# One opening block in place of a setup block and an opening pass, with score chunks over four PSUM areas

**Trace summary.** The page is one execution under the profiler, slowest core; times in us unless marked ns, Lnnn a source line. Parts: engine busy times, 40 slices in busy tenths (PEclk is TensorE's granted clock), DMA queues, the critical chain, the costliest instruction groups (busy, mean ns, idle before and its releaser), DMA issues. The chain is left out here.

```text
span 2586.0 us, 36924 instructions
## 1 busy us (share of the span) xinstructions
PE 2509.3 (97%) x11256; PEld 1891.9 (73%) x11256; DVE 1963.2 (76%) x2621; ACT 1710.3 (66%) x2966; POOL 1367.8 (53%) x1159
## 2 busy tenths in 40 slices
PE   5999999999999999999999999999999998999998
PEld 3677777777777777777777777777777776888887
DVE  7678787878787878787878787877787774666665
ACT  4676767676767677676767676767676761555555
POOL 3466666666666666666666666656665551111111
PEclk8999999999999999999999999999999999999999
DMA  2354545454545454444545445454544444899995
GB/s 89 116 139 111 145 114 142 115 142 122 140 124 140 123 133 130 123 131 123 131 127 129 135 123 141 115 149 115 139 125 117 107 124 169 314 358 355 355 357 209
DMA packets 192316, 406.97 MB, mean 157 GB/s; under 512 B 89360, under 2 KB 93840, under 8 KB 192144
## 3 DMA queue, kind: packets, MB, share of 16 engines
q1 hardware_dynamic: 155424, 271.20, 33.1%
q0 software_dynamic: 36720, 133.71, 20.2%
HBM read 201.66 MB, written 134.22 MB: 130 GB/s over the span
## 5 line engine op out<-in xcount | busy, mean ns | idle before, releaser
L665 ACT ACTIVATE e_val<-ps_st 128x512 f32<-128x512 f32 x1024 | 594.4, 596 | 366.6 <-PE ps_st L533 364.9
L657 ACT ACTIVATE dump<-ps_scores,neg_max 128x1024 bf16<-128x1024 f32 x512 | 570.1, 1113 | 253.1 <-DVE neg_max L785 250.5
L785 DVE TENSOR_REDUCE neg_max<-ps_scores 128x1 fp32r<-128x1024 f32 x512 | 624.2, 1220 | 106.6 <-PE ps_scores L496 105.5
L941 POOL TENSOR_TENSOR e_lo<-e_val,e_hi 128x512 fp32r<-128x512 f32 x256 | 329.8, 1288 | 396.3 <-ACT e_hi L674 248.6
L562 PE MATMUL ps_oy<-e_val,g_val 128*128 128x512 f32 x1024 | 524.2, 593 | 0.0
L533 PE MATMUL ps_st<-theta,phi 97*128 97x512 f32 x1024 | 470.5, 460 | 8.3 <-PEq L977 3.7
L496 PE MATMUL ps_scores<-phi,theta 96*128 96x512 f32 x1024 | 389.5, 462 | 18.7 <-DVE g_pool L753 12.4
L936 POOL CAST e_hi<-e_val 128x512 fp32r<-128x512 f32 x384 | 263.7, 687 | 255.9 <-ACT e_val L665 146.5
L953 POOL TENSOR_TENSOR y_split<-y_val,y_split 128x1024 fp32r<-128x1024 f32 x127 | 310.9, 2448 | 90.1 <-DVE y_split L840 90.1
L923 POOL TENSOR_TENSOR x_lo<-x_raw,x_hi 128x1024 fp32r<-128x1024 f32 x126 | 313.6, 2489 | 84.8 <-ACT x_hi L632 84.8
L496 PEld LDWEIGHTS ps_scores<-phi,theta 96*128 96x128 f32 x1024 | 190.5, 192 | 161.8 <-issue 124.3
(11 more groups left out here) (183 smaller groups left out, 4775.5 us busy)
## 6 DMA issues: line engine op xcount, KB each, us to landing
x_raw<-in_xT SPq DMA_DIRECT2D x128, 512.0 KB, 5.3
x_nat<-in_xN SPq DMA_DIRECT2D x128, 512.0 KB, 5.1
y_sum<-y_val POOLq DMA_DIRECT2D x127, 512.0 KB, 5.5
y_spill<-y_val SPq DMA_DIRECT2D x127, 512.0 KB, 3.4
theta<-y_spill SPq DMA_DIRECT2D x64, 512.0 KB, 6.4
y_split<-y_spill SPq DMA_DIRECT2D x64, 512.0 KB, 6.4
out<-y_val POOLq DMA_DIRECT2D x64, 512.0 KB, 6.0
out<-x_nat POOLq DMA_DIRECT2D x64, 512.0 KB, 6.0
```

The costliest lines, as they stand in the source:

```text
L657: act.activation(dump[:, k % 2, :], half_of("chunk", k), ACT.Exp, bias=neg_max[:, t % TURNS, j:j + 1].bitcast(F32), accum_out=total[:, t % ...
L665: act.activation(e_val[:, q % RING, :], ps_st[:, q % 2, :], ACT.Exp).then_inc(s_e, 1)
L785: dve.tensor_reduce(neg_max[:, t % TURNS, j:j + 1], half_of("chunk", k), AX.X, ALU.max, negate=True).then_inc(s_max, 1)
L941: pool.tensor_tensor(e_lo[:, splits(q) % SPLIT_RING, :], e_val[:, q % RING, :], e_hi[:, splits(q) % SPLIT_RING, :].bitcast(F32), ALU.subtr ...
```

**Timings so far.**

| | us |
|---|---|
| median of 3 runs | 2589.08 |
| range of the runs | 2588.06 to 2593.29 |
| the profiled execution's own time | 2587.64 |
| its span | 2586.0 |
| TensorE busy | 2509.3 (97%) |
| VectorE busy | 1963.2 (76%) |
| ScalarE busy | 1710.3 (66%) |
| GpSimd busy | 1367.8 (53%) |
| mean granted TensorE clock | 0.99 |
| granted clock, 20 to 40 us | 1.00 |
| granted clock, 50 to 70 us | 0.50 |
| granted clock, 80 us on | 1.00 |

**Reference program.**

```python
# layer 0
theta = einsum('bhwc,cd->bhwd', x, w_theta).reshape(B, H * W, -1)       # d = 32
phi = maxpool2x2(einsum('bhwc,cd->bhwd', x, w_phi)).reshape(B, H * W // 4, -1)
attn = softmax(einsum('bnd,bmd->bnm', theta, phi), axis=-1)             # 4096 x 1024 per image
g = maxpool2x2(einsum('bhwc,cd->bhwd', x, w_g))                         # d = 128
x = sigma * einsum('bhwd,dc->bhwc', einsum('bnm,bmd->bnd', attn, g), w_out) + x
# layer 1
f = x_flat - mean(x_flat)                                               # (256, 65536)
ff = (1 - 1e-3) * (f @ f.T / (n - 1)) + 1e-3 * eye(256)
out = solve_triangular(cholesky(ff), eye(256)) @ f * gamma + beta
```

**Modification.** The setup block and the opening pass are replaced by one function, `opening()`, with a single block and no clearing barrier. It uses semaphores of its own. The first x tile is issued ahead of the weights; tiles 2 to 7 of the first image are loaded into `x_nat` and `y_val`. The weights of theta, phi and g are split first, `w_out` later between projections. The second copy of phi is made by ScalarE and not by a DMA, phi's rest is taken in two operations, and the memset of `y_split` is shared by VectorE and GpSimd. The turned g and the 9 chunks rotate over `ps_st`, `ps_oy` and the two halves of `ps_scores`; the turn comes behind two chunks. GpSimd, not VectorE, splits the turned g. `stream` loses its branches for the opening; the work of the main pass is the same.

```diff
-        with nc.Block() as block:
-            @block.sync
-            def _(sp):
-                for dst, src in ((w_t, w_theta), (w_p, w_phi), (w_gs, w_g)):
-                    sp.dma_start(dst[:, :, :], src.rearrange("(a p) d -> p a d", p=P)).then_inc(s_setup_dma, 16)
-                for t in range(2):
-                    sp.dma_start(x_raw[:, t, :, :], xT[0, t]).then_inc(s_first, 16)
-                sp.dma_start(w_o[:, :], w_out).then_inc(s_setup_dma, 16)
-                sp.dma_start(sig[:, :], sigma.partition_broadcast(P)).then_inc(s_setup_dma, 16)
-                for dst, src in ((gam, gamma), (bet, beta)):
-                    for a in range(CC):
-                        sp.dma_start(dst[:, a:a + 1],
-                                     src[a * P:(a + 1) * P].rearrange("(p o) -> p o", o=1)).then_inc(s_setup_dma, 16)
-                sp.wait_ge(s_setup_dma, 16 * SETUP_LOADS)
...
-            @block.vector
-            def _(dve):
-                dve.memset(y_split[:, Y_RING - 2:, :, :].bitcast(F32), 0.0).then_inc(s_const, 1)
-                dve.wait_ge(s_const, 6)
-                for buf in range(2):
-                    dve.tensor_copy(phi[SHIFT:SHIFT + 1, buf, :],
-                                    ones[SHIFT:SHIFT + 1, 0:1].to_broadcast([1, M])).then_inc(s_const, 1)
-                dve.wait_ge(s_setup_dma, 16 * SETUP_LOADS)
-                dve.tensor_scalar(w_o[:, :], w_o[:, :], sig[:, 0:1], None, ALU.mult).then_inc(s_wscaled, 1)
-                dve.wait_ge(s_wscaled, 1)
...
+        first_pool = e_val[0:DA, 0:2, :].rearrange("p r n -> p (r n)")
+        def opening():
+            areas = [ps_st[:, :, :].rearrange("p a n -> p (a n)"), ps_oy[:, :, :].rearrange("p a n -> p (a n)"),
+                     ps_scores[:, 0, :], ps_scores[:, 1, :]]
+            order = [0, 1, None] + list(range(2, LEAD))
+            area_of = {k: areas[n % 4] for n, k in enumerate(order)}
+            def raw_of(k):
+                if 2 <= k < TILES:
+                    room = x_nat[:, k - 2, :, :] if k < 5 else y_val[:, k - 5, :, :]
+                    return room.rearrange("p j c -> p (j c)").rearrange("p (a n) -> p a n", a=CC)
+                return x_raw[:, k % 2, :, :]
+            def tile_cols(k):
+                return slice(k * NT, (k + 1) * NT)
+            def pool_cols(k):
+                return slice(k * P, (k + 1) * P)
+            with nc.Block() as block:
+                @block.sync
+                def _(sp):
+                    def load_x(k):
+                        sp.dma_start(raw_of(k), xT[k // TILES, k % TILES]).then_inc(o_x[k], 16)
+                    load_x(0)
+                    for dst, src in ((w_t, w_theta), (w_p, w_phi)):
+                        sp.dma_start(dst[:, :, :], src.rearrange("(a p) d -> p a d", p=P)).then_inc(o_w, 16)
+                    sp.dma_start(w_gs[:, :, :], w_g.rearrange("(a p) d -> p a d", p=P)).then_inc(o_wg, 16)
+                    for k in range(1, TILES):
+                        load_x(k)
+                    sp.dma_start(w_o[:, :], w_out).then_inc(o_rest, 16)
+                    sp.dma_start(sig[:, :], sigma.partition_broadcast(P)).then_inc(o_rest, 16)
+                    for dst, src in ((gam, gamma), (bet, beta)):
+                        for a in range(CC):
+                            sp.dma_start(dst[:, a:a + 1],
+                                         src[a * P:(a + 1) * P].rearrange("(p o) -> p o", o=1)).then_inc(o_rest, 16)
+                    sp.wait_ge(o_first_lo, 1)
+                    load_x(TILES)
+                    sp.wait_ge(o_xlo, 1)
+                    load_x(TILES + 1)
+                    for t in range(2):
+                        sp.wait_ge(o_max, NC * (t + 1))
+                        for j in range(NC):
+                            cols = slice(t * NT + j * P, t * NT + (j + 1) * P)
+                            sp.dma_start(theta[SHIFT:SHIFT + 1, 0, cols].bitcast(F32),
+                                         neg_max[:, t % TURNS, j:j + 1].bitcast(F32)).then_inc(o_row, 16)
+                    sp.wait_ge(o_rest, 16 * (2 + 2 * CC))
+                    sp.wait_ge(o_row, 16 * 2 * NC)
+                @block.tensor
+                def _(pe):
+                    def project(k):
+                        slot, acc2 = k % 2, ps_scores[:, k % 2, :]
+                        acc, acc_g = acc2[:, 0:NT], acc2[:, NT:2 * NT]
+                        if k >= 2:
+                            pe.wait_ge(o_thlo, k - 1)
+                            pe.wait_ge(o_gpool, k - 1)
+                        else:
+                            pe.wait_ge(o_wlo, 4)
+                        pe.wait_ge(o_xhi, k + 1)
+                        for cc in range(CC):
+                            pe.matmul(acc, w3_hi[:, cc, :], x_hi[:, slot, cc, :], start=(cc == 0), stop=False)
+                            pe.matmul(acc, w3_lo[:, cc, :], x_hi[:, slot, cc, :], start=False, stop=False)
+                        if k == 0:
+                            pe.wait_ge(o_wlo, 5)
+                        for cc in range(CC):
+                            pe.matmul(acc_g, w_g_hi[:, cc, :], x_hi[:, slot, cc, :], start=(cc == 0), stop=False)
+                            pe.matmul(acc_g, w_g_lo[:, cc, :], x_hi[:, slot, cc, :], start=False, stop=False)
+                        if k == 0:
+                            pe.wait_ge(o_first_lo, 1)
+                        else:
+                            pe.wait_ge(o_xlo, k)
+                        for cc in range(CC):
+                            last = pe.matmul(acc, w3_hi[:, cc, :], x_lo[:, slot, cc, :], start=False,
+                                             stop=(cc == CC - 1))
+                        last.then_inc(o_tp, 1)
+                        for cc in range(CC):
+                            last = pe.matmul(acc_g, w_g_hi[:, cc, :], x_lo[:, slot, cc, :], start=False,
+                                             stop=(cc == CC - 1))
+                        last.then_inc(o_g, 1)
+                    def scores(k):
+                        if k == 0:
+                            pe.wait_ge(o_phi2, TILES)
+                            pe.wait_ge(o_philo, 2)
+                        acc = area_of[k]
+                        for h in range(2):
+                            last = pe.matmul(acc[:, h * NT:(h + 1) * NT], theta[0:SHIFT, 0, k * P:(k + 1) * P],
+                                             phi[0:SHIFT, 0, h * NT:(h + 1) * NT], start=True, stop=True)
+                        last.then_inc(o_scores, 1)
+                    def turn_g():
+                        pe.wait_ge(o_gpool, TILES)
+                        pe.wait_ge(o_ident, 4)
+                        acc = area_of[None]
+                        for m in range(MB):
+                            last = pe.transpose(acc[:, m * P:(m + 1) * P], g_pool[:, m, :], ident[:, :])
+                        last.then_inc(o_gT, 1)
+                    for k in range(TILES):
+                        project(k)
+                    pe.wait_ge(o_thlo, TILES)
+                    for n, k in enumerate(order):
+                        before = order[n - 4] if n >= 4 else None
+                        if n >= 4 and before is None:
+                            pe.wait_ge(o_gval, 1)
+                        elif n >= 4:
+                            pe.wait_ge(o_z, before + 1)
+                        if k is None:
+                            turn_g()
+                        else:
+                            scores(k)
...
+                    for k in range(2):
+                        split_x(k)
+                    for k in range(TILES):
+                        theta_hi(k)
+                        if k >= 1:
+                            phi_hi(k - 1)
+                        split_x(k + 2)
+                    phi_hi(TILES - 1)
+                    for k in range(LEAD):
+                        if k == 2:
+                            act.wait_ge(o_gT, 1)
+                            act.copy(g_val[:, 0, :, :].rearrange("p m d -> p (m d)"), area_of[None]).then_inc(o_gval, 1)
+                        exp_sum(k)
...
+                    dve.memset(y_split[:, Y_RING - 2, :, :].bitcast(F32), 0.0).then_inc(o_const, 1)
+                    pairs = [(w_t[:, :, :], slice(k * DA, (k + 1) * DA)) for k in range(3)]
+                    pairs.append((w_p[:, :, :], slice(3 * DA, P)))
+                    pairs = [(raw, w3_hi[:, :, cols], w3_lo[:, :, cols]) for raw, cols in pairs]
+                    pairs.append((w_gs[:, :, :], w_g_hi[:, :, :], w_g_lo[:, :, :]))
+                    dve.wait_ge(o_w, 32)
+                    for k, (raw, hi, _lo) in enumerate(pairs):
+                        if k == 4:
+                            dve.wait_ge(o_wg, 16)
+                        dve.tensor_copy(hi, raw).then_inc(o_whi, 1)
+                    for k, (raw, hi, lo) in enumerate(pairs):
+                        dve.wait_ge(o_whi, k + 1)
```

(165 more changed lines are left out.)

88 lines of the change are left out of this document (51 added, 37 removed).

**Predicted.** The prediction took a chain of waits, not an engine, to bound the kernel up to the first attention step, with TensorE about 99% busy behind it. Gains of 7.5, 1.5, 2.5 and 5.5 made 17 us: 2589 to 2572 us, range 2566 to 2579.

**Effect.** New time over old: 0.9939, so faster.

The new kernel took 2572.56 us (median of 4 runs, 2571.67 to 2575.18) against 2588.57 us for the kernel before beside it: a ratio of 0.9939 with a 95% interval of 0.9925 to 0.9953, or 16.0 us less.

The account below looks back on a forecast made before the run.

Parts of the forecast that it names:

- sum of 17 us: Opening: savings at the start, projections, step to the first scores and chunks together take 17 us off 2589 us.
- the start: Start to first matmul: one x tile and two weights first, memset halved; first matmul at about 6.3 us, 7.5 earlier.
- the chunks: Nine chunks to main block: four areas let VectorE and ScalarE run back to back; 14.8 us, a gain of 5.5.
- That a saving in the opening reaches the end whole: Main block: TensorE about 99% busy and left alone by the change, so the opening's saving reaches the end undiminished.
- The projections: Opening's projections, 28.0 us before: with all tiles loaded early 26.5 us, a gain of 1.5.
- The step to the first scores: Projections to first scores, 5.3 us before: transposes and wait move behind two chunks, last phi pieces cost 2.8; gain 2.5.
- the block's end: End of the chunk stage, before the main block: about 1 us of the 14.8 us forecast for that stage.
- the rival: Earlier projections: clock stays at 0.5, 96 matmuls cost 18.7 us more, about 2591 us, no gain; no separate chance given.
- Falls to half as before: Chunk stage: TensorE's clock falls to half there as in the kernel before; no time given.
- the place forecast: Main block: TensorE's clock rises again at the same place of the block as before; no time given.

Follow-up runs that it names:

- the second set: The new kernel once more, unchanged, timed beside the kernel before: 2572.22 us (5 runs) against 2587.35 us, ratio 0.9942.

**Why the prediction was right on the time and wrong in one step.**

The main cause is the opening's shorter chain of waits, by 6.8 us up to the first matmul and 4.9 us over the nine score chunks: the block behind it began 13.8 us earlier in one profile and 15.0 us in another (at 53.72 and 52.55 us against 67.55), while that block stayed within 0.6 us of its length (2069.2 us before, 2069.0 and 2068.6 after). The time fell by 16.0 and 15.1 us. The forecast was 2572 us and the measurement 2572.56, but of the terms of its sum of 17 us one was wrong, and two, the start and the chunks, came close with a part of their reasoning wrong.

- **That a saving in the opening reaches the end whole: right.** Over six versions of the opening the gap to the old kernel ran from 8.7 to 16.5 us, and followed the earlier start of the main block, whose own length stayed within 2067.6 to 2069.6 us. With the chunks put back on two areas the gap was 8.7 us for an 8.6 us earlier start.
- **The start, forecast at 7.5 us: 6.8 measured.** The first matmul went from 13.95 to 7.12 us, not to 6.3. The forecast took one x tile and two weights as all that comes first; but VectorE rounds `w_g` before it forms the first rests, and waited for it until 6.23 us, as its load stood behind a whole x tile. With the old order of loads and pieces put back the first matmul was at 14.79 us and the kernel took 2577.4 us.
- **The projections, forecast at 1.5 us from the early tiles: 0.1 measured. This step failed.** It took the waits for x as the only ones. The tiles did arrive early, but two VectorE pieces that the change put between the projections lay behind running GpSimd instructions: two copies of ones took 5.25 us in place of 1.29, a cast of `w_out` 2.38 in place of 0.29. TensorE then waited 1.09 and 1.62 us for VectorE to release PSUM. With both pieces moved elsewhere the projections took 24.9 us instead of 27.9 and the kernel 2569.6 us. Loading the tiles one by one cost the projections nothing as the kernel stands (27.9 us), and 2.7 us with VectorE freed (27.6 against 24.9). The gain was there and was covered by a new wait. Nor were the loads all that held the old projections up: TensorE waited there 1.5 us for x's rest and 0.8 us for theta, which VectorE gave late behind subtractions of phi's rest that took 2.0 to 2.3 us beside GpSimd and 0.28 us without it. What those cost the old projections was not tested by itself.
- **The step to the first scores, forecast at 2.5 us: 2.0 measured.** TensorE idles 3.36 us there: VectorE takes phi's rest of seven tiles (1.08 us) ahead of the last tile's pooling, and that only after ScalarE's copy, for which it sat idle 1.48 us. In the old kernel one held subtraction of 2.01 us lay in this step, so the transposes' new place need not be the whole of the gain; neither it nor the missing barrier was tried alone.
- **The chunks, forecast at 5.5 us: 4.9 and 5.9 measured in two profiles.** Four areas let VectorE run its maxima back to back. With two areas every other chunk waited 1.08 us for an exponential, and the stage took 20.7 us in place of 15.4. The forecast's 1 us for the block's end was too small: 2.0 us passed from the last exponential at 51.74 us. By the trace the end is set neither by the maxima nor by the exponentials but by the small DMAs that write the maxima into theta. The eighth maximum ended at 49.38 us, four DMAs were issued up to 51.2 us, each landed 2.0 us later, and the main block began at 53.72.
- **The clock: the rival did not come.** The rival was a granted clock that stays at half through the earlier projections. It was 1.00 from 6 to 38 us, and the 18.7 us are absent. Only the first tile's matmuls followed each other at 0.43 us, as elsewhere at half clock, against 0.235 later, in the old kernel as in the new; the profile's granted clock does not show it. "Falls to half as before" was only half right for the chunk stage: the mean was 0.61 from 38 to 42 us in one profile, 0.97 from 42 to 46, and half from 50 us on, where the old kernel had half throughout from 46 us. In the other profile of the same kernel it stayed full from 38 to 42 us and the stage was 1.0 us shorter. The clock rose again 7.7 us into the main block before, and about 8.9 and 7.8 us into it in the new kernel's two profiles, so the place forecast was right to about 1 us.

The agreement of 2572 with 2572.56 is therefore partly luck. The trace shows 13.8 us, not 17; in that run the whitening stage was 1.8 us shorter than before (387.2 us against 389.0), which the second set did not repeat (389.6 us).

The Trainium skill, page "SBUF — State Buffer", section "Who interferes with whom", says that VectorE in a 2-port mode and GpSimd take one shared pair of ports as an exclusive lock and that issue order decides who blocks. The trace agrees: a 0.3 us cast issued 0.31 us after a 2.53 us GpSimd subtraction ended 0.16 us behind it. No run here shows the mode or the port.

The windows of the new kernel where the clock moved, in its first profile (us; busy time and count of PE, PEld, DVE, ACT, POOL, granted clock, DMA share, GB/s):

```profile
34.00:38.00 4.00, 0.98 (x5) 0.46 (x3) 2.55 (x4) 2.71 (x6) 0.00 (x0) 1.00 0.00 0
38.00:42.00 4.00, 3.66 (x14) 3.21 (x15) 3.24 (x4) 1.61 (x3) 3.66 (x2) 0.61 0.00 0
42.00:46.00 4.00, 2.98 (x10) 1.29 (x8) 3.51 (x4) 3.88 (x7) 3.26 (x3) 0.97 0.00 0
46.00:50.00 4.00, 1.46 (x4) 0.59 (x4) 4.00 (x4) 4.00 (x8) 1.17 (x1) 0.89 0.08 3
50.00:54.00 4.00, 0.28 (x1) 0.31 (x2) 0.51 (x1) 1.74 (x4) 0.00 (x0) 0.50 0.08 1
```

The same stretches of the second profile:

```profile
34.00:38.00 4.00, 0.80 (x4) 0.32 (x2) 2.73 (x4) 2.71 (x6) 0.00 (x0) 1.00 0.00 0
38.00:42.00 4.00, 3.08 (x16) 2.18 (x16) 3.81 (x5) 1.84 (x3) 3.83 (x2) 1.00 0.01 4
42.00:46.00 4.00, 3.44 (x8) 1.65 (x8) 3.94 (x5) 4.00 (x8) 3.32 (x3) 0.68 0.04 0
```

In the first profile the granted clock fell to 1.2 GHz after TensorE had been busy for 0.98 of 4 us, came back to 2.4 GHz while it was busy for most of the time, and fell again in the sparse chunks. In the second it had been busy for 0.80 of 4 us and the clock fell only after 42 us, so these figures alone do not say when it falls.

**What to carry to other kernels.**

In an opening bound by waits, add up the stages between the marks that nothing can pass (first matmul, end of projections, first scores, main block), and ask of each what the change makes the next-latest wait. A small VectorE copy or cast moved into a busy stage has to be priced by what GpSimd runs at that moment: 0.3 us became 2.4 here, 0.65 became 4.6, and together they hid a 2.7 us gain. Where the block behind is saturated, the start of that block in a trace tells the gain to about 1 us, where a few timed runs left 3 to 6 us open.

**What had not been expected.**

- The same program had a granted clock of 0.61 and of 1.00 from 38 to 42 us in two profiles, after the same 3.4 us of idle TensorE. The stage of 15 us was 1.0 us longer in the first.
- Between the last matmul of `scores_t` and the whitening stage the kernel with its chunks on two areas took 64.6 us against 60.1 in the new kernel's first profile; its mean granted clock was 0.61 from 2160 to 2190 us. That profiled execution was 2582.4 us, at the top of its six runs (2574.1 to 2582.4). Such spreads late in the kernel are as large as half the effects looked for here.
- A 0.5 KB DMA of a row of maxima landed 1.9 to 2.0 us after its issue, and the four of a tile needed 1.8 us from first issue to last; together with the block's end 4.3 us lie between the eighth maximum and the main block. Whether other queues for these DMAs would shorten it was not tried.
